# Macaron layer: layernormed tiles transposed by DMAs, with rings, in-place residuals and an evenly spread filler

### Which function is being tuned?

```python
def _layernorm(x, axis=-1, eps=1e-5):
    m = jnp.mean(x, axis=axis, keepdims=True)
    v = jnp.var(x, axis=axis, keepdims=True)
    return (x - m) / jnp.sqrt(v + eps)
...
    def _L0_attn_ref(hidden_states, Wq, Wk, Wv, q_to_latent, v_up, Wo):
...
        Q = (hidden_states @ Wq.T).reshape(B_, T_, H, D)
        latent_k = hidden_states @ Wk.T
        latent_v = hidden_states @ Wv.T
        q_latent = jnp.einsum('bthd,hdl->bthl', Q, q_to_latent)
        inv_sqrt_L = 1.0 / math.sqrt(L)
        logits = jnp.einsum('bthl,bsl->bhts', q_latent, latent_k) * inv_sqrt_L
...
        logits = jnp.where(causal[None, None], logits, NEG)
...
        band = (jnp.abs(i - j) <= RA_WINDOW) & causal
        logits = jnp.where(band[None, None], logits + RA_ALPHA * logits_recip, logits)
        attn = jax.nn.softmax(logits, axis=-1)
        V_exp = jnp.einsum('btl,hld->bthd', latent_v, v_up)
        ctx = jnp.einsum('bhts,bshd->bthd', attn, V_exp)
        out = ctx.reshape(B_, T_, H * D) @ Wo.T
        return out

    def _L0_ffn_ref(x, U, V, W1, b1, W2, b2):
...
        h = jax.nn.relu(jnp.einsum('bsd,de->bse', x, W1) + b1)
        alpha = jax.nn.softmax(jnp.einsum('bse,ek->bsk', h, W2) + b2, axis=-1)
        vx = jnp.einsum('krd,bsd->bskr', V, x)
        uvx = jnp.einsum('kdr,bskr->bskd', U, vx)
        out = jnp.einsum('bsk,bskd->bsd', alpha, uvx)
        return out

    x = L0_attn_hidden_states
    # --- layer 0 (macaron) ---
    x = x + 0.5 * _L0_ffn_ref(_layernorm(x, axis=-1), L0_ffn_U, L0_ffn_V, L0_ffn_W1, L0_ffn_b1, L0_ffn_W2, L0_ffn_b2)
    x = x + _L0_attn_ref(_layernorm(x, axis=-1), L0_attn_Wq, L0_attn_Wk, L0_attn_Wv, L0_attn_q_to_latent, L0_attn_v_up, L0_attn_Wo)
    x = x + 0.5 * _L0_ffn_ref(_layernorm(x, axis=-1), L0_ffn_U, L0_ffn_V, L0_ffn_W1, L0_ffn_b1, L0_ffn_W2, L0_ffn_b2)
    return x
```

### What was edited?

The transposes of XN for blocks 2 to 7, of XH for the eight own tiles, and of the last FFN's inputs for own tiles 0 to 6 leave TensorE. SP issues DMA transposes in their place: from the normed rows in SBUF straight into the tile that the matmuls read (XN, X3), or, for the own tiles, from rows stored untransposed in DRAM. The normed rows have a ring of three buffers in place of two, and so do the loads of the weights to be folded, which go two ahead in place of one. The attention's residual is loaded in one DMA of a whole tile into the buffer where the sum is formed, and the last FFN's first residuals into the buffers of its output, in place of pieces through a small ring. The filler of attention tiles 3 to 7 is one list spread over all their steps, with the preparation of the next tile at set steps; the logarithm part of the query bound (QL) is a token of its own.

```diff
     return [[('B1', b, 2 * t, 0), ('B1', b, 2 * t + 1, 0)],
             [('R1', b, t, 0), ('XN', b, 2 * t, 0)],
             [('XN', b, 2 * t + 1, 0)],
-            [('XP', b, 2 * t, 0), ('XP', b, 2 * t + 1, 0)]]
+            [('XP', b, 2 * t + h, 0) for h in range(2) if b < 2]]
...
-COST = {'QS': 0, 'XH': 0, 'F3': 0, 'SP': 0, 'A': 1, 'Z': 2, 'ZT': 1, 'T': 1}
+COST = {'QS': 0, 'QL': 0, 'XH': 0, 'F3': 0, 'SP': 0, 'A': 1, 'Z': 2, 'ZT': 1,
+        'T': 1, 'X3': 0, 'CT': 2, 'QT': 2}
...
-def spread(j, fill):
+def first_part(tok):
+    if tok[0] in ('Q', 'WO', 'W1', 'V'):
+        return tok[3] == 0
+    return tok[0] != 'Z'
+
...
+def spread(tiles, fill, at):
...
-    steps = [n for n, s in enumerate(STEPS) if s[0] == j]
+    steps = [n for n, s in enumerate(STEPS) if s[0] in tiles]
...
+    due = []
...
             pj, phg, pi = STEPS[n - LAG]
             if pi == 4 * pj + 3:
                 o.append(('CE', pj, phg, 0))
+        due += at.get(n, [])
+        if not fill or first_part(fill[0]):
+            o += due
+            due = []
         while c >= LAG and fill and spent * (len(steps) - LAG) <= total * (
                 c - LAG):
+            if first_part(fill[0]):
+                o += due
+                due = []
             spent += COST.get(fill[0][0], 4)
             o.append(fill.pop(0))
-    return o + fill
+    return o + fill + due
+
...
+def placed():
...
+    at = {}
+    for j in range(8):
+        n0, count = STEP_NO[(j, 0, 0)], 16 * j + 16
+        if j > 0:
+            at.setdefault(n0 + LAG + 4, []).append(('CT', j - 1, 0, 0))
+        if j < 7:
+            at.setdefault(n0 + count // 8, []).extend(
+                [('A', j + 1, 0, 0), ('QS', j + 1, 0, 0)])
+            at.setdefault(n0 + count // 2, []).append(('QL', j + 1, 0, 0))
+            for p in range(2):
+                at.setdefault(n0 + 3 * count // 4 + p, []).append(
+                    ('QT', j + 1, p, 0))
+    return at
...
-    o += [('KM1', 0, 0, 0), ('QS', 0, 0, 0), ('X2', 7, 1, 0)]
-    o += q_parts(4) + [('QT', 0, 0, 0), ('QT', 0, 1, 0)]
...
+    o += [('KM1', 0, 0, 0), ('QS', 0, 0, 0)]
+    o += q_parts(4)[:4] + [('QL', 0, 0, 0)] + q_parts(4)[4:]
+    o += [('QT', 0, 0, 0), ('QT', 0, 1, 0)]
...
+    at = placed()
+    for j in range(3):
+        o += spread([j], q_parts(5 + j), at)
+    wo = [wo_parts(j) for j in range(8)]
+    own = [own_parts(j) for j in range(8)]
+    x3 = [x3_parts(j) for j in range(8)]
...
-    o += spread(0, prep(1) + q_parts(5) + qt(1))
...
-    o += spread(3, prep(4) + wo_parts(0) + ct(2) + own_parts(0)
-                + wo_parts(1)[:4] + x3_parts(0) + wo_parts(1)[4:] + qt(4)
-                + own_parts(1))
-    o += spread(4, prep(5) + wo_parts(2)[:2] + ct(3) + x3_parts(1)
-                + wo_parts(2)[2:] + own_parts(2) + wo_parts(3)[:4]
-                + x3_parts(2) + wo_parts(3)[4:] + own_parts(3) + qt(5)
...
-                + u8[5:8] + x3_parts(5) + wo_parts(6) + own_parts(6)
-                + u8[8:11] + x3_parts(6))
+    fill = wo[0]
+    for j in range(3):
+        fill += (wo[j + 1][:2] + own[j] + wo[j + 1][2:6] + x3[j]
+                 + wo[j + 1][6:])
+    fill += own[3] + x3[3] + w1_parts(8, 0, 8) + wo[4]
+    fill += w1_parts(8, 8, 9) + own[4] + w1_parts(8, 9, 16) + v_parts(8)
+    fill += x3[4] + wo[5] + u8[:2] + own[5] + u8[2:4] + x3[5]
+    fill += wo[6] + u8[4:5] + own[6] + u8[5:7] + x3[6]
+    o += spread([3, 4, 5, 6, 7], fill, at)
     for n in range(576 - LAG, 576):
         o.append(('CV', n, 0, 0))
-    o += [('CE', 7, 3, 0)] + u8[11:14] + ct(7) + u8[14:15] + wo_parts(7)
-    o += own_parts(7) + u8[15:] + x3_parts(7)
+    o += [('CE', 7, 3, 0)] + u8[7:9] + [('CT', 7, 0, 0)] + u8[9:12] + wo[7]
+    o += own[7] + u8[12:] + x3[7]
...
-RINGS = {'xsl': 3, 'xsp': 6, 'xal': 3, 'fsl': 2, 'fos': 4, 'w1l': 16,
-         'x2l': 2, 'wrl': 4, 'yst': 2, 'x2s': 2, 'x2r': 4,
+RINGS = {'xsl': 3, 'xsp': 6, 'xal': 3, 'fsl': 3, 'fos': 3, 'w1l': 16,
+         'x2l': 2, 'wrl': 4, 'yst': 4, 'x2s': 2, 'x2r': 4, 'xnd': 3,
+         'x1l': 2, 'y8l': 4,
...
-        xn = [sb(f'xn{i}', 1024) for i in range(2)]
-        x2th = sb('x2th', 1024)
+        xn = [sb(f'xn{i}', 1024) for i in range(3)]
...
+        def xn_free(n):
+
+            if on_pe(NORMED[n - 4]):
+                k = NORMED[n - 4]
+                src = ('XP' if k[0] == 'XN' else 'X3', k[1] % 8, k[2])
+                return S['x2p'], N_X[src]
+            return R['xnd'][(n - 1) % 3], 16 * moved(n - 3)
...
-                        if b == 0 and k % 8 == 0:
+                        if b == 0 and k % 8 == 0 and a < 2:
                             t.wait_ge(S['xh'], 8 * a + 7 + k // 8)
+                        elif b == 0 and k % 8 == 0:
+                            for h in range(4):
+                                n = N_XN[('XN', a, 2 * h + k // 8)]
+                                t.wait_ge(R['xnd'][(n - 1) % 3],
+                                          16 * moved(n))
...
-                        t.wait_ge(S['x3e'], 8 * (a - 8) + 7 + p // 2)
+                        for j in range(4 * (a - 8), 4 * (a - 8) + 4):
+                            n = N_XN[('XH', 8 + j, p // 2)]
+                            if j == 7:
+                                t.wait_ge(S['x3e'], 1 + p // 2)
+                            else:
+                                t.wait_ge(R['xnd'][(n - 1) % 3],
+                                          16 * moved(n))
...
-                elif st in ('XP', 'X2', 'X3'):
-                    n = N_X[key]
+                elif st == 'XP' or st == 'X3' and a == 7:
+                    n = N_XN[('XN', a, b) if st == 'XP' else
...
-                    v.tensor_tensor(dst, bank_of(key)[:, :], xa[i % 3][:, :],
+                    v.tensor_tensor(dst, bank_of(key)[:, :], dst,
...
-                elif st == 'X2':
-                    n = N_X2[key]
-                    s.wait_ge(S['x2p'], N_X[key])
-                    if n > 1:
-                        s.wait_ge(S['x2ts'], 16 * (n - 1))
-                    s.activation(x2th[:, :], bfv(bank_of(key)),
-                                 AF.Copy).then_inc(S['x2e'], 1)
...
-                    if f + 1 < len(FOLDS):
+                    if f + 2 < len(FOLDS):
                         g.wait_ge(S['fold'], f)
-                        load_fold(f + 1)
+                        load_fold(f + 2)
...
+            def load_x1(a):
+                y.dma_start(out=x1b[a % 2][:, :], in_=x1_d[a]).then_inc(
+                    R['x1l'][a % 2], 16)
...
-                y.wait_ge(S['x2ts'], 32 * j + 32)
-                y.dma_start(out=x2t[j % 2], in_=x2t_d[j]).then_inc(
-                    R['x2l'][j % 2], 16)
+                for h in range(2):
+                    n = N_XN[('XH', j, h)]
+                    y.wait_ge(R['xnd'][(n - 1) % 3], 16 * moved(n))
+                y.dma_start(
+                    out=x2t[j % 2].rearrange("p (k n) -> p k n", k=16),
+                    in_=x2n_d[j], transpose=True).then_inc(
+                        R['x2l'][j % 2], 16)
             y.dma_start(out=cf[:, :], in_=cf_in[:, :]).then_inc(S['cfl'], 16)
...
+                    if a >= 2:
+                        if b == 0:
+                            y.wait_ge(S['v'], N_V[('V', a - 2, 3)])
+                        t0, k0 = 128 * (b // 2), 8 * (b % 2)
+                        y.dma_start(
+                            out=xh[a % 2][:, :].rearrange(
+                                "p (k n) -> p k n", k=16)[
+                                    :, k0:k0 + 8, t0:t0 + 128],
+                            in_=xn[(i - 1) % 3][:, :],
+                            transpose=True).then_inc(
+                                R['xnd'][(i - 1) % 3], 16)
...
+                elif st == 'XH' and a < NB:
+                    n = N_XN[key]
+                    y.wait_ge(S['xh2'], n)
+                    y.dma_start(out=x2n_d[a][:, 1024 * b:1024 * b + 1024],
+                                in_=xn[(n - 1) % 3][:, :]).then_inc(
+                                    R['xnd'][(n - 1) % 3], 16)
...
+                elif st == 'X3' and a < 7:
+                    n = N_XN[('XH', 8 + a, b)]
+                    y.wait_ge(S['xh2'], n)
+                    if a >= 4:
+                        y.wait_ge(S['v'], N_V[('V', 8, 3)])
+                    t0 = 128 * (a % 4)
+                    y.dma_start(
+                        out=x3t[:, 8 * b:8 * b + 8, t0:t0 + 128],
+                        in_=xn[(n - 1) % 3][:, :], transpose=True).then_inc(
+                            R['xnd'][(n - 1) % 3], 16)
+                    if b == 1 and a + 2 < 8:
+                        y.wait_ge(R['x2s'][a % 2], 16 * (a // 2 + 1))
+                        load_x1(a + 2)
```

More of the change, by code:

```diff
@@ L33, in back_half @@
 def back_half(a):
-    own = [('X2', a - 1, 1, 0)] if a > 0 else []
-    return ([('V', a, 0, 0)] + own
+    return ([('V', a, 0, 0)]
             + [('Z', a, 3, 0), ('V', a, 1, 0), ('ZT', a, 0, 0),
@@ L248, with on_pe, moved @@
```

(113 more changed lines are left out.)

119 lines of the change are left out of this document (44 added, 75 removed), and 2 rows, old and new, of the table SIGNALS.

### Where does the old version spend its time?

The page is one execution under the profiler, slowest core; times in us unless marked ns, Lnnn a source line. Parts: engine busy times, 40 slices in busy tenths (PEclk is TensorE's granted clock), DMA queues, the critical chain, the costliest instruction groups (busy, mean ns, idle before and its releaser), DMA issues.

```text
span 1498.5 us, 28766 instructions; the slowest of 8 cores (1477.4 to 1498.5 us)
## 1 busy us (share of the span) xinstructions
PE 1370.4 (91%) x9835; PEld 715.3 (48%) x9835; DVE 633.8 (42%) x1173; ACT 555.3 (37%) x1013; POOL 86.4 (6%) x111
## 2 busy tenths in 40 slices
PE   3969899999999999999999999989899999998598
PEld 2425445545454444454454544555555555554244
DVE  4212363644645636636524256535633131334104
ACT  3321122241331232222311202677666766884010
POOL 3000000000000000100000001110101010000000
PEclk9989999999999999999999999999999999999799
DMA  9996652993984965948826434032232210435633
GB/s 205 180 191 117 119 151 57 185 198 85 175 175 92 177 148 119 208 104 202 262 79 183 132 91 134 16 114 72 86 100 72 72 58 2 118 103 136 232 124 113
DMA packets 78923, 194.27 MB, mean 130 GB/s; under 512 B 8640, under 2 KB 17216, under 8 KB 75968
## 3 DMA queue, kind: packets, MB, share of 16 engines
q1 hardware_dynamic: 64672, 155.59, 37.2%
q0 software_dynamic: 14112, 36.84, 15.4%
HBM read 178.89 MB, written 46.14 MB: 150 GB/s over the span
## 4 chain that ended last, share of the span: by engine, by line
PE 73%; DMA 13%; DVE 6%; issue 4%; ACT 2%; SPq 0%; another core or an unknown queue 0%; DVEq 0%; ACTq 0%; POOLq 0%
PE ps_w L532 21%; PE ps_m L589 8%; PE ps_m L639 7%; PE ps_m L547 6%; PE ps_w L768 5%; DMA mix<-wq 3%; PE ps_m L826 3%; PE ps_m L726 3%; DMA mix<-wop 3%; PE ps_m L768 3%; DMA xsb<-xt 2%; PE ps_kv L801 2%; PE ps_x L801 2%; PE ps_kv L594 2%; PE ps_m L658 2%
## 5 line engine op out<-in xcount | busy, mean ns | idle before, releaser
L532 PE MATMUL ps_w<-xh,w1s 128*128 128x512 bf16 x2048 | 468.6, 383 | 1.0 <-DMA w1s<-w 1.0
L532 PEld LDWEIGHTS ps_w<-xh,w1s 128*128 128x128 bf16 x2048 | 196.0, 99 | 233.9 <-issue 18.6
L1198 ACT ACTIVATE hb<-ps_w,cf_sb 128x512 bf16<-128x512 f32 x135 | 92.3, 684 | 472.4 <-PE ps_w L532 313.7
L768 PE MATMUL ps_w<-w1s,kt_sb 65*128 65x512 bf16 x384 | 145.9, 390 | 11.1 <-ACT q2l_sb L1257 7.6
L589 PE MATMUL ps_m<-vw,xh 128*128 128x512 bf16 x512 | 144.0, 383 | 6.2 <-DMA vw<-varr 4.9
L639 PE MATMUL ps_m<-uw,sT 128*128 128x512 bf16 x596 | 146.1, 379 | 3.6 <-DVE sp L918 2.6
L1257 ACT ACTIVATE q2l_sb<-ps_w 128x512 bf16<-128x512 f32 x192 | 111.3, 598 | 34.4 <-PE ps_x L801 14.4
L1257 ACT ACTIVATE vupt_sb<-ps_w 128x512 bf16<-128x512 f32 x192 | 111.5, 598 | 33.3 <-PE ps_kv L801 16.9
L948 DVE SCALAR_TENSOR_TENSOR xa<-ps_m,sg,xa 128x512 f32<-128x512 f32 x96 | 71.5, 745 | 102.2 <-PE ps_m L639 96.5
L594 PE MATMUL ps_kv<-wkv_sb,xh 128*128 128x128 bf16 x512 | 112.9, 220 | 0.0
L547 PE MATMUL ps_m<-xh,w1s 128*128 128x512 bf16 x400 | 99.1, 383 | 0.0
(11 more groups left out here) (184 smaller groups left out, 1558.6 us busy)
## 6 DMA issues: line engine op xcount, KB each, us to landing
xa<-xt SPq DMA_DIRECT2D x128, 256.0 KB, 5.7
xsb<-xt SPq DMA_DIRECT2D x58, 512.0 KB, 9.5
w1s<-w_d SPq DMA_DIRECT2D x32, 512.0 KB, 3.6
x_d<-x1buf SPq DMA_DIRECT2D x12, 1024.0 KB, 7.7
xa<-x_d SPq DMA_DIRECT2D x48, 256.0 KB, 3.8
w1s<-w POOLq DMA_DIRECT2D x16, 512.0 KB, 34.2
mix<-wq POOLq DMA_DIRECT2D x32, 256.0 KB, 8.7
mix<-wop POOLq DMA_DIRECT2D x32, 256.0 KB, 7.6
```

The source lines that it names most:

```text
L532: mm = t.matmul(pw[:, :], w1s[:, 2048 * b + 128 * k:2048 * b + 128 * k + 128], xh[a % 2][:, 512 * k:512 * k + 512], start=(k == 0), stop=( ...
L768: mm = t.matmul(pw[:, :], kt_sb[:, 128 * i:128 * i + 128], qat[j % 2][:, 512 * hg:512 * hg + 512], start=True, stop=not extra)
L1198: s.activation(hb[b % 4][:, :], pw[:, :], AF.Relu, bias=b1[:, b:b + 1]).then_inc(S['relu'], 1)
```

### How fast was the old version?

| | before |
|---|---|
| time, median of 3 runs | 1515.78 us (1494.86 to 1647.27) |
| the profiled execution's own time | 1500.19 us |
| its span, slowest of 8 cores | 1498.5 us (others from 1477.4) |
| PE busy | 1370.4 us, 91% |
| DVE busy | 633.8 us, 42% |
| ACT busy | 555.3 us, 37% |
| transposes through TensorE (L658) | 768 of 128x128, in 96 groups of eight |
| DMA issued by SP, share of 16 engines | 155.59 MB, 37.2% |
| DMA issued by GpSimd | 36.84 MB, 15.4% |

### What was predicted before the run?

TensorE was taken to bound every stretch the change touches. From the profiled 1500 us: minus 39 (transposes), 14 (residual loads) and 10 (filler and ring), plus 13 (late transposes, slower loads), gives 1450 us, range 1405 to 1515.

### Faster or slower?

The kernel now needs 3.9% less time.

The changed kernel takes 1434.87 us, against 1505.32 us for the kernel before beside it. The ratio is 0.9608, with a 95% interval of 0.9574 to 0.9642, so it is faster by 3.9%, which is 59 us of the 1494 us that two of the four executions of the kernel before took (1493.85 and 1494.86).

A forecast was written before the change was run, and what follows sets the result against it.

The forecast's parts named there:

- largest term: Whole kernel: 78 groups of eight transposes leaving TensorE, at 0.50 us each, save 39 us.
- two others: Residual loaded whole and early, at the attention's end: 14 us saved; even filler and deeper weight-fold ring: another 10 us.
- 78 groups of 0.50 us are 39 us.: Blocks 2 to 7, the attention's own tiles and last FFN: transposes leaving TensorE save 0.50 us a group, 39 us.
- Loading the residual whole and early removes 14 us.: End of the attention: two residual loads in the chain, 7.54 and 6.30 us, vanish; 14 us saved.
- The two loads: End of the attention: two loads of the residual in the chain, 7.54 and 6.30 us, which the change removes.
- Filler and ring another 10 us.: Even filler and deeper weight-fold ring together give back another 10 us, an estimate from TensorE's idle left.
- The ring: Deeper ring for loads of the weights to be folded; shares one 10 us saving with the even filler.
- 13 us for transposes that land late, mainly before the last FFN.: Mainly before the last FFN's first matmuls: PE waiting on late transposes, plus slower loads beside them, costs 13 us.
- The way to slower: 62 transposes of 256 KB hold DMA engines 6 us each; up to 135 us lost, about 1570 us; slower chance 0.19.

### Why was the prediction right, and where its terms were wrong?

The forecast was 1450 us, faster by more than 2%, and the kernel takes 1434.9 us at a ratio of 0.9608. The direction and the range held. That the sum came so near is in part luck: its largest term was too large, two others too small, and the errors cancelled.

**The main cause** of the 59 us is that TensorE no longer waits for late loads and stores; without that, the transposes that left it came to little. With all 78 groups of transposes moved to DMAs, and loads and filler as before, the kernel took 1481.7 us, 0.7% less than the kernel before (ratio 0.9926), or 11 us. The other 48 us came only with the loads, the buffers and the filler: on the slowest core TensorE's waits for the loads of the weights to be folded fell from 18.7 us to 1.2, and its two waits of 7.10 and 9.74 us before the last FFN to one of 1.67.

Undone one at a time in the changed kernel, the whole residual loaded early into its place (with the larger output buffers) is worth 28 us, the weights to be folded loaded two ahead 26 us, 62 of the 78 moved groups of transposes 23 us, and the even filler 11 us. These add up to 88, since each is worth more where the others are in place. So the split depends on the order: with the 62 groups back on TensorE and all else as changed, the time was already 2.4%, or 36 us, under the kernel before (ratio 0.976), and there the 62 groups add 23 us. How much of the 36 is due to the other 16 groups was not measured by itself.

**"78 groups of 0.50 us are 39 us."** This step failed. TensorE's slots were read rightly, but a freed slot became time only where nothing else then ended last. Of 48 groups in the first phase, 24 us by their slots, the median core gained 10 us: its first attention step came at 889.1 us with those transposes on TensorE and at 879.1 without. The 14 groups within the attention were worth 13 us there beside the even filler, for 7 us of slots, since on TensorE they also made the Wo products wait 8.5 us for VectorE's copy out of PSUM; beside the old filler they were worth 2 us (438.7 us of attention before, 436.6 with the transposes moved alone). And the time is that of the slowest core: moved alone, the transposes shortened the median core by 19 us but the slowest by 11.

The 16 groups of the attention's own tiles were in no run put back by themselves; their share stays open. An estimate of about 12 us, from the median core's first attention step: it came at 919.5 us in the kernel before, and at 907.2 with the 62 groups on TensorE and the weights to be folded one ahead, where these 16 groups are the main thing that differs up to there. Their slots are 8 us. Besides, TensorE had waited before for ScalarE to copy them out of PSUM (who waited for whom, slowest core: us in total, times, longest):

```profile
PE ps_x L649 <- ACT x2th L1233: 5.9, 4, 2.3
```

Nor is the fall of 40.9 us in TensorE's busy time the measure of the transposes. With 62 groups back, its busy time was 1348.9 us on the slowest core, 21.5 us under the kernel before with only 16 groups gone, 8 us by their slots. The rest fits the clock: the mean granted clock was 0.972 on the slowest core before and 0.983 in that run, and where TensorE had waited 9.74 us its next 16 matmuls took 6.12 us in place of 3.61.

**"Loading the residual whole and early removes 14 us."** The mechanism was right but only half of it. The size was 16 us with the old filler and 28 us with the new, which leaves more work that reads the residual to the tail. The two loads were part of the price: behind them the chain of the kernel before goes through 8.93 us of a store of an output piece, for which VectorE waits because there are only two output buffers. The change also gave that output larger buffers. Together these were why TensorE waited 7.10 and 9.74 us before, and why its next 16 matmuls took 6.12 us in place of 3.61. With the whole residual and the old filler the two waits are 1.6 and 1.7 us.

**"Filler and ring another 10 us."** The even filler alone measured 11 us, beside transposes that have left TensorE. The ring was the term most under-sized: one load ahead in place of two costs 26 us in the changed kernel (18 to 34 us by this ratio's interval alone), and 18 us to the first attention step even with the 62 groups on TensorE. The waits for these loads were in the profile before, 18.7 us in all on the slowest core (7.0 for Wq, 6.2 for Wo, 5.5 for the first folded weights), and were lumped into a small estimate. In the changed kernel they are 1.2 us.

**"13 us for transposes that land late, mainly before the last FFN."** The place was wrong, and the size too small. Before the last FFN's first matmuls TensorE waited once, 6.6 us. The larger give-back is in the first phase, where 14 of the 24 us of slots did not become time. There the residual pieces of the first FFN arrive late, and so do the stores that free the buffers of the folded weights: VectorE's waits from 130 to 880 us on the slowest core of the changed kernel (us, times, longest) are

```profile
DVE xa L1005 <- DMA xa<-xt: 31.9, 12, 8.5
...
DVE mix L1089 <- DMA wop_d<-mix: 23.2, 5, 7.0
...
DVE mix L1089 <- DMA wql_d<-mix: 18.8, 5, 6.1
...
DVE x1buf L1005 <- DMA xa<-xt: 14.0, 7, 5.7
```

Before, the waits for the residual pieces were 5.2 and 0.2 us, and there were none for these stores. The change took one of the four buffers of the folded weights; with three buffers and the 62 groups on TensorE the waits for the stores were 3.5 us and those for the pieces 19.4, so both grow beside the DMA transposes (those for the stores with the weights two ahead: 42.0 us, against 5.9 with one ahead). What the fourth buffer would be worth was not tested. One wait from load to matmul, on that core: SP issues a transpose, which lands 18.2 us later, and behind it a load of a piece (start us, us), which lands 15.1 us later,

```profile
649.49 7.16 SPq L1436 DMA_TRANSPOSE xh<-xn  x1
...
659.03 1.11 SPq L1400 DMA_DIRECT2D xa<-xt  x1
```

VectorE waits for that piece before it can free a PSUM bank,

```profile
674.22 0.75 DVE L1005 SCALAR_TENSOR_TENSOR xa<-ps_m,sg,xa 128x512 f32<-128x512 f32 x1 [8.46 <-DMA xa<-xt]
```

and TensorE for the bank, after which 16 matmuls take 5.11 us where the same 16 took 3.63 just before:

```profile
664.41 3.63 PE L585 MATMUL ps_w<-xh,w1s 128*128 128x512 bf16 x16
...
675.12 0.64 PE L771 MATMUL ps_m<-mix,vupt_sb 128*64 128x512 bf16 x2 [6.00 <-DVE xa L1005]
675.69 5.11 PE L585 MATMUL ps_w<-xh,w1s 128*128 128x512 bf16 x16
```

Whether SP's one queue or the DMA engines themselves make these loads late was not separated: both are fuller, and the DMA share there is 1.02. It is not SP's queue alone: the weights to be folded are loaded by GpSimd's queue, and they too land a little later beside the DMA transposes, 7.8 us after their issue against 7.3 with the 62 groups on TensorE (the residual pieces 5.9 against 5.2; means over all cores from 140 us on).

**The way to slower**, six us of all DMA engines for each transpose, did not come. No row of the kernel before gave that price. A transpose lands 5.7 us after its issue by the median, but holds the engines for less: with the 62 groups on TensorE the share of SP's queue was 35.5% of 1453.6 us, and in the changed kernel, which differs by these alone, 45.4% of 1431.8 us, so 134 us more for 62 pieces of 256 KB, 2.2 us a piece. That is over twice what 256 KB cost the engines on that queue before, 0.9 us (37.2% of 1498.5 us for 155.59 MB).

### What carries over to other kernels?

Work taken off the busiest engine is worth its slot only where no load ends last; before a price is put on the slots, every wait of that engine in the same stretch is to be read, and the transfers that the change adds beside those loads. When engine work is turned into DMAs, look in the same change at the rings of the loads that the engine then reaches sooner, on other queues too: here the transposes moved alone gave 11 us, and 48 of the 59 came only with rings, residuals and filler. A ring one deeper was worth 18 us even without the DMA transposes. Where the time is the slowest core's, read the spread of the cores as well: the transposes moved alone gave the median core 19 us and the slowest 11. A load or store in the chain can cost more than its own length: here the granted clock was 0.50 in such waits, and the first 16 matmuls took 6.12 us in place of 3.61.

### What did the runs show of the hardware?

A DMA transpose of 256 KB is many small packets. Packets under 512 B rose from 8640 to 89984, 81344 more for 78 pieces, over a thousand each. In landing it is near a plain load of the same size (5.7 us against 5.2, medians on the slowest core), but it took 2.2 us of all DMA engines where a plain 256 KB took 0.9, and SP is held 1.58 us by the median issue in the first phase and up to 7.5 us, where a plain issue of the residual's pieces takes 0.33. The Trainium skill, on the page "Advanced Engine Details and Errata", in the section "X-Bar Transpose (TRN2)", says that such DMAs are as fast as regular ones; the landing times agree, the issue times and the time on the engines do not. The Trainium skill's page "DMA: Bandwidth & Descriptors", section "DMA Transpose (X-bar)", has a plain DMA transpose issued by Sync or Scalar only; all 70 here were issued by SP.

One short wait was enough for the granted clock to fall. In the changed kernel TensorE was without work for 6.00 us up to 675.12 us on the slowest core; from 672 to 678.5 us the granted clock was 0.50, and from 680.7 us on 1.00 again. A share of 1.00 is 2.4 GHz, and 0.50, as in the wait at the end of the attention before, is 1.2 GHz.
